# Cross-attention's keys and values projected during layer 0's routing, and time mixing's root ahead of the logarithm

### What is the reference?

```python
def stablemax(x):
    s = jnp.where(x >= 0, x + 1.0, 1.0 / (1.0 - x))
    return s / jnp.sum(s, axis=-1, keepdims=True)
# H = 16 heads of 16 features
q = query @ Wq.T + bq
k = key_value @ Wk.T + bk
v = key_value @ Wv.T + bv
scores = einsum('bhqd,bhkd->bhqk', q, k) / sqrt(16)
out = einsum('bhqk,bhkd->bhqd', stablemax(scores), v) @ Wo.T + bo
```

### What was edited?

Four parts:

- The keys and values of the cross-attention are projected in the routing (`route_tokens`, renamed `route_and_project`; keys into bank 5 of PSUM, values into bank 6), two batches per group, on TensorE, with ScalarE evicting them to SBUF and 64 DMAs storing them to DRAM (256 KB each).
- The cross-attention loads them back. Keys are stored without the zeros that keep the two heads of 32 rows apart; eight DMAs of 16 rows for each batch put them into a zeroed buffer. GpSimd spreads the values into the layout with a column of ones.
- In the cross-attention, two copies (`zT`, `oT`) go from ScalarE to VectorE; the projection of the queries moves from quad 2 to quad 1, and the statistics of a batch are taken tile by tile in quads 1 and 3.
- In time mixing the look-ahead of gathered rows goes from 5 to 4 batches. ScalarE's order becomes root, exponentials, logarithm, normalise, transposed copy; on VectorE `centre` moves behind `gates`.

```diff
 # route_and_project: TensorE
+            def keys(b):
+                pe.wait_ge(c_in[b % 2], 16 * (b // 2 + 1))
+                if b:
+                    pe.wait_ge(k_ready, DC * b)
+...
+            def values(b):
+                if b:
+                    pe.wait_ge(v_ready, b)
+...
             turn(0)
+            pe.wait_ge(x_in, 48)
             for i in range(N):
                 if i + 1 < N:
                     turn(i + 1)
                 logits(i)
                 if i:
                     ranks(i - 1)
+                for b in range(B // N * i, B // N * (i + 1)):
+                    keys(b)
+                    values(b)
 # its DMA queue
+            for b in range(B):
+                sp.wait_ge(k_ready, DC * (b + 1))
+                sp.dma_start(t["keys"][b], kT[b % 2][:]...).then_inc(k_out[b % 2], 16)
+                sp.wait_ge(v_ready, b + 1)
+                sp.dma_start(t["values"][b], v[b % 2][:]...).then_inc(v_out[b % 2], 16)
+                if b + 2 < B:
+                    sp.wait_ge(v_raw, b + 1)
+                    sp.dma_start(cT[b % 2][:], d["ctxT"][b + 2]).then_inc(c_in[b % 2], 16)
 # ScalarE
+            turned(0)
+            act.wait_ge(x_in, 48)
             for i in range(N):
+                if i + 1 < N:
+                    turned(i + 1)
+                for b in range(B // N * i, B // N * (i + 1)):
+                    keys(b)
+                    values(b)
 # layer1_rwkv: ScalarE
-                if known(b - 1):
-                    logarithm(b - 1)
                 if known(b + AHEAD):
                     root(b + AHEAD)
                 if known(b):
                     exponentials(b)
+                if known(b - 1):
+                    logarithm(b - 1)
+                if known(b + AHEAD - 1):
+                    normalise(b + AHEAD - 1)
                 if known(b + 2):
                     turned(b + 2)
                 if known(b - 1):
                     gates(b - 1)
-                if known(b + 4):
-                    normalise(b + 4)
 # layer1_rwkv: VectorE
                 if known(b - 1):
                     ratio(b - 1)
-                if known(b + AHEAD):
-                    centre(b + AHEAD)
                 if known(b - 2):
                     add(b - 2)
                 if known(b - 1):
                     gates(b - 1)
+                if known(b + AHEAD):
+                    centre(b + AHEAD)
 # layer1_stablemax: TensorE
                     if quad == 1:
                         if known(b + 1):
-                            keys(b + 1)
+                            queries(b + 1)
                         if known(b - 1):
                             weighted(b - 1, 3)
                     if quad == 2:
                         if known(b - 1):
                             by_token(b - 1)
-                        if known(b + 1):
-                            queries(b + 1)
                         if known(b):
                             weighted(b, 0)
                     if quad == 3:
                         if known(b - 1):
                             by_feature(b - 1)
-                        if known(b + 1):
-                            values(b + 1)
 # layer1_stablemax: VectorE
                     if quad == 0:
+                        if known(b + 1):
+                            turned(b + 1)
...
                     if quad == 1:
                         if known(b + 1):
-                            keys(b + 1)
+                            queries(b + 1)
+                        if known(b - 2):
+                            stats(b - 2, 0)
...
                     if quad == 3:
+                        if known(b - 1):
+                            by_feature(b - 1)
                         if known(b - 2):
-                            stats(b - 2)
+                            stats(b - 2, 1)
 # layer1_stablemax: GpSimd
+                if b > 1:
+                    pool.wait_ge(v_in[b % 2], 16 * (b // 2))
+                    if b > 3:
+                        pool.wait_ge(pv_raw, QUADS4 * (b - 3))
+                    nc.gpsimd.tensor_copy(vx[b % 2][:, :, :, 0:XD], v[b % 2][:]...).then_inc(v_ready, 1)
```

More of the change, by code:

```diff
@@ L834 @@
 EX, EF = 8, 512
+XH = 16
+XD = D // XH
+SIDE_COLS = DC * S
 EFC = EF // P
@@ L853, in layer0_experts, with route_and_project @@
              "rows": nc.dram_tensor("expert_rows", (EX * EXPERT_ROWS, D), FP).ap()}
-        route_tokens(nc, t, d, bank, s)
+        route_and_project(nc, t, d, bank, s)
         run_experts(nc, t, d, bank, s)
-def route_tokens(nc, t, d, bank, s):
+def route_and_project(nc, t, d, bank, s):
     ctx = ExitStack()
@@ L881, in route_tokens @@
         zero = sb("zero", [P, GROUP_TILES, D])
+        wk, wv, ecols = sb("wk", [P, DC, D]), sb("wv", [P, DC, D]), sb("ecols", [P, 3, DC])
+        cT = [sb(f"cT{k}", [P, DC, S]) for k in range(2)]
+        kT = [sb(f"kT{k}", [P, DC, S]) for k in range(2)]
+        v = [sb(f"v{k}", [P, TB, D]) for k in range(2)]
         (w_in, big_in, zero_set, z_ready, zT_raw, zT_ready, lg_raw, lg_ready, steps, both_ready, past_ready, rank_raw, slot_ready, total_raw, last_ready, exp_ready, zero_out) = (
             sem(n) for n in ("w_in", "big_in", "zero", "z", "zT_raw", "zT", "lg_raw", "lg", "steps", "both", "past", "rank_raw", "slot", "total", "last", "exp", "zero_out"))
+        x_in, k_raw, v_raw, k_ready, v_ready = (sem(n) for n in ("x_in", "k_raw", "v_raw", "k", "v"))
+        c_in, k_out, v_out = [[sem(f"{n}{k}") for k in range(2)] for n in ("c_in", "k_out", "v_out")]
+        K, V = bank[DC + 3], bank[DC + 4]
         sent = [sem(f"sent{k}") for k in range(RING)]
@@ L894, in _ @@
                 sp.dma_start(dst[:], d[src]).then_inc(w_in, 16)
+            for dst, src in ((wk, "ewk"), (wv, "ewv"), (ecols, "ecols")):
+                sp.dma_start(dst[:], d[src]).then_inc(x_in, 16)
+            for b in range(2):
+                sp.dma_start(cT[b][:], d["ctxT"][b]).then_inc(c_in[b], 16)
             for dst, src in ((s["w2"], "cw2"), (s["b1"], "cb1"), (s["b2"], "cb2")):
                 sp.dma_start(dst[:], d[src]).then_inc(big_in, 16)
+            for b in range(B):
+                sp.wait_ge(k_ready, DC * (b + 1))
+                sp.dma_start(t["keys"][b], kT[b % 2][:].rearrange("p c s -> p (c s)")).then_inc(k_out[b % 2], 16)
+                sp.wait_ge(v_ready, b + 1)
+                sp.dma_start(t["values"][b], v[b % 2][:].rearrange("p n d -> p (n d)")).then_inc(v_out[b % 2], 16)
+                if b + 2 < B:
+                    sp.wait_ge(v_raw, b + 1)
+                    sp.dma_start(cT[b % 2][:], d["ctxT"][b + 2]).then_inc(c_in[b % 2], 16)
             sp.wait_ge(zero_set, 1)
@@ L902, in _ @@
             sp.wait_ge(zero_out, 16 * EX)
+            for k in range(2):
+                sp.wait_ge(k_out[k], 16 * B // 2)
+                sp.wait_ge(v_out[k], 16 * B // 2)
             sp.wait_ge(big_in, 48)
@@ L943, in ranks @@
                 nc.tensor.matmul(RANK[:, 0:TT * EX], ones[:], past[i % 2][:, 0:TT, :].rearrange("p n e -> p (n e)"), start=False, stop=True).then_inc(rank_raw, 1)
+            def keys(b):
+                pe.wait_ge(c_in[b % 2], 16 * (b // 2 + 1))
+                if b:
+                    pe.wait_ge(k_ready, DC * b)
+                for e in range(DC):
+                    for c in range(DC):
+                        last = nc.tensor.matmul(K[:, e * S:(e + 1) * S], wk[:, c, e * P:(e + 1) * P], cT[b % 2][:, c, :], start=c == 0, stop=c == DC - 1)
+                last.then_inc(k_raw, 1)
+            def values(b):
+                if b:
+                    pe.wait_ge(v_ready, b)
+                for n in range(TB):
+                    for c in range(DC):
+                        last = nc.tensor.matmul(V[:, n * D:(n + 1) * D], cT[b % 2][:, c, n * P:(n + 1) * P], wv[:, c, :], start=c == 0, stop=c == DC - 1)
+                last.then_inc(v_raw, 1)
             pe.wait_ge(w_in, 16 * len(LOADS))
             turn(0)
+            pe.wait_ge(x_in, 48)
             for i in range(N):
@@ L957, in _, with turned @@
         def _(act):
-            for i in range(N):
+            def turned(i):
                 if i > 1:
@@ L963, in _, with keys, values @@
                     nc.scalar.activation(zT[i % 2][:, c, :], H[c][:], ACT.Copy).then_inc(zT_ready, 1)
+            def keys(b):
+                act.wait_ge(k_raw, b + 1)
+                if b > 1:
+                    act.wait_ge(k_out[b % 2], 16 * (b // 2))
+                for c in range(DC):
+                    nc.scalar.activation(kT[b % 2][:, c, :], K[:, c * S:(c + 1) * S], ACT.Identity, bias=ecols[:, 1, c:c + 1]).then_inc(k_ready, 1)
+            def values(b):
+                act.wait_ge(v_raw, b + 1)
+                if b > 1:
+                    act.wait_ge(v_out[b % 2], 16 * (b // 2))
+                nc.scalar.activation(v[b % 2][:], V[:].rearrange("p (n d) -> p n d", n=TB), ACT.Copy).then_inc(v_ready, 1)
+            turned(0)
+            act.wait_ge(x_in, 48)
```

(93 more changed lines are left out.)

1 line of the change is left out of this document (removed).

### Where does the old version spend its time?

How to read it: one execution, slowest core, us unless ns; L and a number is a source line. 1 busy time by engine, 2 the same in 40 slices (tenths; PEclk the granted TensorE clock), 3 DMA queues, 4 the chain that set the end, 5 groups by cost and what they waited for, 6 DMA issues and landing times. The chain is left out here.

```text
span 3309.0 us, 57886 instructions
## 1 busy us (share of the span) xinstructions
PE 2804.7 (85%) x20822; PEld 2145.3 (65%) x20823; DVE 2106.5 (64%) x3809; ACT 1626.3 (49%) x2796; POOL 676.1 (20%) x640
## 2 busy tenths in 40 slices
PE   4999888996556999997888888799999998177799
PEld 2777654443546888886777776566666665166688
DVE  4555548886451111112799998688888887888544
ACT  1333257784111222221555554699999997188000
POOL 0111104444671001002422210211111110000600
PEclk9999989997558999998899999899999999599899
DMA  3000062222234444443211100100000000044554
GB/s 121 1 1 1 25 213 86 80 87 96 89 118 132 146 141 143 142 144 117 64 36 36 35 20 1 31 14 14 11 14 14 14 14 1 32 185 190 192 190 150
DMA packets 110265, 260.04 MB, mean 79 GB/s; under 512 B 15344, under 2 KB 53232, under 8 KB 101360
## 3 DMA queue, kind: packets, MB, share of 16 engines
q1 hardware_dynamic: 83312, 196.46, 17.6%
q0 software_dynamic: 18048, 52.45, 4.8%
q10 hardware_dynamic: 8704, 8.39, 0.7%
HBM read 169.17 MB, written 88.08 MB: 78 GB/s over the span
## 5 line engine op out<-in xcount | busy, mean ns | idle before, releaser
L1767 DVE TENSOR_SCALAR e_low<-bank 128x2048 f32<-128x2048 f32 x128 | 293.4, 2292 | 71.6 <-PE bank L1639 71.6
L1161 ACT ACTIVATE cx_h<-bank,c_b 128x256 f32<-128x256 f32 x288 | 120.7, 470 | 410.9 <-PE bank L1116 410.9
L1116 PE MATMUL bank<-cx_zT,cx_w 128*128 128x256 f32 x1152 | 263.3, 382 | 2.2 <-DMA cx_w<-cw_dram 1.3
L1127 PE MATMUL bank<-c_w,cx_h 128*128 x1152 | 260.4, 379 | 0.0
L1591 ACT ACTIVATE e_low<-e_low 128x2048 f32<-128x2048 f32 x128 | 245.8, 1920 | 2.1
L1588 ACT ACTIVATE e_low<-e_low 128x2048 f32<-128x2048 f32 x128 | 244.3, 1909 | 0.0
L1116 PEld LDWEIGHTS bank<-cx_zT,cx_w 128*128 128x128 f32 x1152 | 220.9, 192 | 33.0 <-DMA cx_w<-cw_dram 1.7
L2140 PE MATMUL bank<-f_wout,fd_q 128*128 128x256 f32 x1024 | 222.8, 381 | 19.6 <-DVE fd_q L2159 19.6
L1127 PEld LDWEIGHTS bank<-c_w,cx_h 128*128 128x128 f32 x1152 | 213.6, 190 | 25.9
L2140 PEld LDWEIGHTS bank<-f_wout,fd_q 128*128 128x128 f32 x1024 | 195.7, 191 | 46.5 <-DVE fd_q L2159 19.9
L1169 DVE COPY cx_zT<-bank 128x512 f32<-128x512 f32 x72 | 49.8, 692 | 245.1 <-PE bank L1108 245.1
(11 more groups left out here) (357 smaller groups left out, 6475.2 us busy)
## 6 DMA issues: line engine op xcount, KB each, us to landing
cx_w<-cw_dram SPq DMA_DIRECT2D x72, 512.0 KB, 3.3
hidden<-fu_h SPq DMA_DIRECT2D x32, 1024.0 KB, 3.9
fd_h<-hidden SPq DMA_DIRECT2D x32, 1024.0 KB, 5.0
cx_rows<-expert_rows SPq DMA_DIRECT2D x72, 256.0 KB, 3.3
slot_y<-cx_y POOLq DMA_DIRECT2D x72, 256.0 KB, 2.5
X<-x_dram SPq DMA_DIRECT2D x4, 2048.0 KB, 16.0
g_cT<-ctxT_dram SPq DMA_DIRECT2D x32, 256.0 KB, 5.4
queries<-g_qT SPq DMA_DIRECT2D x32, 256.0 KB, 5.5
```

Of the source, the lines that this page charges most:

```text
L1116: last = nc.tensor.matmul(H[k][f // 2][:, (f % 2) * GROUP_ROWS:(f % 2 + 1) * GROUP_ROWS], w1[k][:, c, f * P:(f + 1) * P], zT[k][:, c, :], ...
L1127: last = nc.tensor.matmul(Y[k][:, n * D:(n + 1) * D], h[k][:, f, n * P:(n + 1) * P], w2[:, bass.ds(e, 1), f, :].rearrange("p o d -> p (o d ...
L1767: nc.vector.tensor_scalar(flat(low[n % RING][:]), HEADS4.rearrange("p r s -> p (r s)"), -1.0, 0.0, ALU.mult, ALU.max).then_inc(neg_ready, 1)
```

### How long did it take before?

| | |
|---|---|
| time, median of 3 (lowest to highest) | 3312.42 us (3311.18 to 3315.53) |
| the profiled execution | 3310.68 us, span 3309.0 us |
| TensorE matmul / weight load | 2804.7 us (85%) / 2145.3 us (65%) |
| VectorE | 2106.5 us (64%) |
| ScalarE | 1626.3 us (49%) |
| GpSimd | 676.1 us (20%) |
| mean DMA rate | 79 GB/s |

### Did it help?

The kernel now needs 3.3% less time.

The changed kernel takes 3200.59 us (median of 8 runs, 3197.86 to 3207.19) against 3312.09 us (8 runs, 3310.22 to 3315.53): 111.5 us less, ratio 0.9665, 95% interval 0.9654 to 0.9675. The profiled execution took 3196.13 us, its span is 3194.4 us.

A forecast was written before the change was run, and what follows sets the result against it. Each stage had its own bound: TensorE in cross-attention, GpSimd's scatter with TensorE filling the group's period in routing, VectorE's root wait in time mixing. Sum: -60 + 20 - 15 = -55, 3258 us; range 3215 to 3305.

The forecast's parts named there:

- all three terms of the sum: Whole program: cross-attention 60 us saved, routing 20 us added, time mixing 15 us saved; together -55 us.
- those two quads fall to the loop over the single set of score banks: Cross-attention, quads 2 and 3: from about 5.5 us to some 4.8, bound by scores, clip and second clip.
- The forecast's mechanism: Cross-attention: TensorE, busy 97.44 of 100 us, is the bound; taking keys and values off it shortens each batch.
- the failed term: Cross-attention: a batch goes from about 21.9 to about 20.0 us, 32 x 1.9 = 60 us saved.
- Its own pieces: Cross-attention: quad 1 loses its 0.64 us wait for ScalarE's copy; quads 2 and 3 fall from about 5.5 to some 4.8.
- Quad 0, which was to stay: Cross-attention: quad 0 of each batch keeps its length.
- the group's period of 10.8 us: Routing: a group of eight takes about 10.8 us; TensorE's old some 3 us plus new 7.7 fill it almost exactly.
- The strongest way to slower: Routing: TensorE stays at half clock, a group needs 5.2 + 15.4 us, +157 us, program near 3395; slower overall 0.13.
- The waits on loads and stores: Routing: context loads and stores competing with the scatter add 1 to 1.5 us per group, 20 us.
- a wait for the logarithm: Time mixing: part of VectorE's removed root wait returns as this wait, so 15 us saved of some 36.

### Why was the prediction wrong?

The forecast was 55 us less with a range of 7 to 97; the kernel became 111.5 us faster. The side was right, but all three terms of the sum were too pessimistic: by 28 us in the routing, 15 in time mixing and 16 in cross-attention. These are 59 us by the stages of the two profiled executions, which lie 114.6 us apart; the medians lie 111.5 apart and put the miss at 56.5.

The main cause of the gain is cross-attention, 76 of the 111.5 us. It has three parts:

- TensorE's own work. Keys and values took 3.86 of its 21.93 us per batch. With as much work put back, two quads of four had their old lengths to 0.01 us, and 42.5 us came back. The forecast's step that those two quads fall to the loop over the single set of score banks (scores 1.15, clip 2.29, second clip 1.22 us, 4.8 with gaps) was right: 4.70 and 4.88 us.
- The waits of TensorE for copies on ScalarE. With only the two copies back on ScalarE the stage lost 21 us; with load and copies both back, 65.4 of the 76. The last 10.7 us belong to what neither edit put back: most of it is 0.29 us per batch in quad 1, where TensorE waited 0.64 us for a copy in the kernel before and 0.32 with both put back. Which of the old kernel's other work made that difference stays open.
- The start. The first batch's keys and values no longer stand ahead of its scores: the first clip comes 16.6 us after the stage begins instead of 24.0 (22.0 in two other executions of the same stage), 5 to 7 us that the forecast left out. (The work put back brings part of this back too, so the three parts overlap.)

The forecast's mechanism held here, and its size was short: the failed term is the price of a batch, and the start that it left at nothing. It took 1.9 us off a batch and 2.22 went. Its own pieces, 0.64 us for quad 1 and 1.4 for quads 2 and 3, come to 2.04, and measured 0.68 and 1.37. Quad 0, which was to stay, lost 0.17.

In the routing the forecast added 20 us, and 8 were gained in the profiled execution (2 to 8 in four executions of this routing). The step that failed is the group's period of 10.8 us, which the forecast took as given. It expected the clock to rise, but used that only to fit TensorE's new 7.7 us into the period, and did not ask what the period is made of. GpSimd needs 10.1 us for eight DMAs (0.97 us each and 0.30 between them); the groups took 10.4 and 11.6 in turn, because the slots came from a chain through TensorE at a granted clock of 0.50, which is the 1.2 GHz level. With the new work TensorE was granted full clock from 821 us to 981 us; the chain got shorter and hid behind the scatter, and most groups took 10.1 us. The proof is the kernel before with matmuls added there whose results nobody reads, and nothing else: 0.93 of the clock, the chain's largest piece on TensorE 25.9 us where it took 48.0, and the routing 8 us shorter. The Trainium skill says, in "TensorE: Matmul & The Clock Gate", Part 1 on the HAM clock gate, that the clock is held back by default and that activity releases it. The trace agrees: 0.50 with TensorE busy 85 of 180 us, 0.93 with 148 of 170. The strongest way to slower, a TensorE that stays at half clock (3395 us), did not occur.

The waits on loads and stores, priced at 1 to 1.5 us per group, were there but mostly hidden. The DMA share rose from 0.30 to 0.73, and the scatter landed 3.3 us after its issue instead of 2.4. TensorE's wait for the context was 0.2 us in all. In the profiled execution a late landing lengthened one group to 11.0 us; in two others of the same routing it did so to two and four groups, together with a fall of the clock, and the routing took 205 us instead of 199.5.

In time mixing 15 us were forecast out of a wait of some 36 us for the root, on the ground that part would return as a wait for the logarithm. It did not: 30.1 us were gained, and the same 30 with this part alone (3282.56 us). The missing thought was what the root had waited behind: ScalarE stood 21.2 us in 24 batches at the logarithm, whose input was not there yet, and the exponentials stood behind it too. They also moved ahead of it. With the root alone moved, a wait did come back, 0.58 us per batch, but at the exponentials and not at the logarithm, and the stage gained 18.7 us. That this is close to the forecast 15 is luck: those were meant for the whole reorder. With all of it, ScalarE's wait at the logarithm is 0.4 us in 25 batches, and VectorE was busy 343.71 of 350 us.

### What carries over to other kernels?

Before charging new work to an engine, look at its granted clock in that stretch: a half-idle engine at half clock that sits in a serial chain may speed the chain up when it is given work. When a wait is removed by a reorder, ask what the next instruction in that engine's order waits for; if that moved too, little may come back. Work taken off a full engine is worth only what lies above the next limit (here 42.5 of the 32 x 3.86 = 124 us that TensorE was spared); here it paid to move the small copies that the engine then waits for in the same step.

### What did the runs show of the hardware?

Loads and stores beside an indirect scatter left its issue alone and delayed its landing: an issue took 970 ns on GpSimd before and 972 ns after, with the DMA share at 0.30 and 0.73, while the median from issue to landing went from 2.4 to 3.3 us. With the unread matmuls alone, without loads and stores, it stayed at 2.4.

Adding matmuls whose result nobody reads made a whole kernel 0.35% faster (ratio 0.9965, 0.9954 to 0.9975). In that kernel's routing TensorE was busy for all of 830 to 930 us, and still its granted clock fell from 1.00 to 0.50 for 3.4 us at 919 us; the next group took 11.1 us instead of 10.1. What made it fall there these runs do not show.
